# Masked linear attention: two strips of key by query products issued alternately

**Profile.** The page is one execution under the profiler, slowest core; times in us unless marked ns, Lnnn a source line. Parts: engine busy times, 40 slices in busy tenths (PEclk is TensorE's granted clock), DMA queues, the critical chain, the costliest instruction groups (busy, mean ns, idle before and its releaser), DMA issues. The chain is left out here.

```text
span 4643.6 us, 71401 instructions
## 1 busy us (share of the span) xinstructions
PE 3729.9 (80%) x22928; PEld 3052.8 (66%) x22928; DVE 3300.6 (71%) x8998; ACT 2440.0 (53%) x5233; POOL 1527.2 (33%) x3759
## 2 busy tenths in 40 slices
PE   2388999898548888999845888889974688889997
PEld 1267777777436777777733777777863477777785
DVE  5977888882387788888148778888715877788851
ACT  1266666762136666666214666666521556666642
POOL 1354333420134443332014444432201444434210
PEclk8567777767657777777666777767766677776777
DMA  3000000000000000000000000000000000000000
GB/s 102 1 1 4 4 4 2 2 1 3 8 1 1 4 4 3 2 2 2 2 8 1 4 4 1 3 2 2 2 2 8 1 4 4 4 1 3 2 2 3
DMA packets 23924, 24.97 MB, mean 5 GB/s; under 512 B 6278, under 2 KB 22679, under 8 KB 23450
## 3 DMA queue, kind: packets, MB, share of 16 engines
q1 hardware_dynamic: 13198, 12.11, 0.9%
q10 hardware_dynamic: 10252, 7.38, 0.5%
HBM read 15.30 MB, written 4.19 MB: 4 GB/s over the span
## 5 line engine op out<-in xcount | busy, mean ns | idle before, releaser
L867 ACT ACTIVATE signs<-scores,limit 128x256 bf16<-128x256 f32 (+6 forms) x896 | 743.3, 830 | 267.5 <-POOL limit L1021 116.6
L673 PEld LDWEIGHTS ps_o<-v,probs 128*128 128x128 f32 x4608 | 760.8, 251 | 173.6 <-ACT probs L875 103.4
L673 PE MATMUL ps_o<-v,probs 128*128 128x17 f32 x4608 | 792.7, 311 | 98.7 <-ACT probs L875 73.5
L875 ACT ACTIVATE probs<-ring 128x512 f32<-128x512 f32 (+3 forms) x768 | 373.2, 486 | 800.0 <-PE ring L652 763.6
L1201 DVE MAX8 tops<-rest 128x8 f32<-128x256 f32 (+6 forms) x896 | 741.9, 828 | 31.2
L1021 POOL TENSOR_SCALAR limit<-sums,step_size,limit 128x1 f32<-128x1 f32 x448 | 206.8, 462 | 1227.5 <-ACT signs L867 1227.5
L651 PE MATMUL ring<-qT,kT 128*128 128x128 bf16 x2304 | 424.4, 264 | 110.4 <-issue 107.0
L652 PE MATMUL ring<-identb,drop 128*128 128x128 bf16 x2304 | 428.0, 266 | 0.0
L867 ACT ACTIVATE signs<-scores,first_limit 128x256 bf16<-128x256 f32 (+6 forms) x448 | 371.1, 828 | 105.6 <-DVE scores L1150 56.1
L622 PE MATMUL sring<-kT,qT 96*128 96x512 bf16 (+3 forms) x768 | 265.7, 407 | 193.2 <-DVE scores L1150 189.7
L1150 DVE TENSOR_SCALAR_CACHE_REDUCE scores<-sring 128x512 f32<-128x512 f32 (+3 forms) x768 | 400.6, 545 | 10.1 <-PE sring L625 4.9
(11 more groups left out here) (194 smaller groups left out, 7316.3 us busy)
## 6 DMA issues: line engine op xcount, KB each, us to landing
w<-in_W ACTq DMA_DIRECT2D x2, 2048.0 KB, 11.1
X<-in_x SPq DMA_DIRECT2D x32, 128.0 KB, 2.1
out<-X SPq DMA_DIRECT2D x32, 128.0 KB, 1.7
down_rows<-in_W_con ACTq DMA_DIRECT2D x1, 1024.0 KB, 6.0
up_rows<-in_W_expT SPq DMA_DIRECT2D x1, 1024.0 KB, 11.5
w_qkv<-in_WqkvT SPq DMA_DIRECT2D x1, 768.0 KB
down_tree<-in_down_tree ACTq DMA_DIRECT2D x1, 512.0 KB
up_tree<-in_up_tree SPq DMA_DIRECT2D x1, 512.0 KB
```

What stands on the lines that cost most here:

```text
L673: last = nc.tensor.matmul(ps_o[:, h, :], probs[:, pv[0] % NP, j * P:(j + 1) * P], k["v0"][:, kt, h, :], start=(kt == 0), stop=(kt == t))
L867: nc.scalar.activation(signs[:, 0:width], scores[:, n % NS, 0:width], ACT.Sign, bias=at, scale=-1.0, accum_out=sums[:, n % NR, j:j + 1]).t ...
L875: nc.scalar.activation(probs[:, ex[0] % NP, 0:cw], ps[:, 0:cw], ACT.Exp, scale=1.0 / SCALE)\
```

**Old kernel.**

| what | value |
|---|---|
| median of three runs | 4650.68 us |
| profiled execution, its own time | 4645.2 us |
| profiled execution, span | 4643.6 us |
| TensorE busy with products | 3729.9 us (80%) |
| TensorE busy with weight loads | 3052.8 us (66%) |
| VectorE busy | 3300.6 us (71%) |
| ScalarE busy | 2440.0 us (53%) |
| GpSimd busy | 1527.2 us (33%) |
| mean granted TensorE clock | 0.711 |

**Computes.**

```python
q = (jax.nn.elu(q) + 1.0 + FEAT_EPS) / jnp.sqrt(jnp.asarray(E, q.dtype))
k = jax.nn.elu(k) + 1.0 + FEAT_EPS
kv = jnp.einsum('blhe,blhf->blhef', k, v)
kv_cumsum = jnp.cumsum(kv, axis=1)
k_cumsum = jnp.cumsum(k, axis=1)
num = jnp.einsum('blhe,blhef->blhf', q, kv_cumsum)
den = jnp.einsum('blhe,blhe->blh', q, k_cumsum)[..., None] + FEAT_EPS
out = (num / den).reshape(B, L, D)
```

**Patch.** In stages 10 and 11 both banks are taken first, and the loop over the four products is put outside the loop over the two strips. Products then go strip 0, strip 1, strip 0, strip 1 and so on, each strip into its own bank as before. Each bank is signalled by its strip's fourth product. The number of products, their shapes and their operands stay.

```diff
                     pe.wait_ge(s["emptied"], qk1_items[0])
 
-                    for a in ((0, 1) if r == 10 else (2, 3)):
-                        ps = dbank()
-                        at = slice(a * PAD, a * PAD + DH)
-                        for g in range(NG):
+                    pair = (0, 1) if r == 10 else (2, 3)
+                    banks = [dbank() for a in pair]
+                    for g in range(NG):
+                        for a, ps in zip(pair, banks):
+                            at = slice(a * PAD, a * PAD + DH)
                             last = nc.tensor.matmul(ps[:, g * P:(g + 1) * P], kT1[at, g, :], qT1[at, g, :], start=True, stop=True)
-                        last.then_inc(s["dfilled"], 1)
+                            if g == NG - 1:
+                                last.then_inc(s["dfilled"], 1)
                     att_item[0] = ditems[0]
```

**Predicted.** TensorE was taken to bound the kernel, with 11.9 of 14.7% in the chain of waits. Savings of 26% of 150 us, 39 us, were cut to 27 us for other waits, giving 4624 us, 4596 to 4653 in 8 of 10.

**Effect.** About level: a run takes 0.23% more time than it did.

| | before | after |
|---|---|---|
| median of 15 runs each | 4647.87 us | 4658.32 us |
| ratio, 95% interval | | 1.0023 [1.0015, 1.0031] |
| profiled execution, its own time | 4645.2 us | 4656.83 us |
| its span | 4643.6 us | 4655.3 us |
| mean granted clock | 0.711 | 0.703 |

The account below looks back on a forecast made before the run.

Parts of the forecast that it names:

- More than half of this line's time sets the end: Changed TensorE line: 0.8% of the last pass's span, some 150 us over four alike passes; over half sets the end.
- Products in different strips overlap: TensorE stage: no product is removed; time is saved only where neighbouring products overlap more by sitting in different strips.
- One switch of strips saves 0.16 us; six more take 1.0 us off 3.62 us: TensorE stage at 1.2 GHz: seven strip switches instead of one save 1.0 us of 3.62 us; half that at 2.4 GHz.
- 15 steps of 0.21 us: TensorE weight loads: 3.15 us at one per 0.21 us, against 3.0 us seen; basis for 0.16 us per switch.
- The first bank is complete about 2.4 us after the stage begins, and VectorE gains about 0.4 us: VectorE masks: first bank later, second earlier; two 0.69 us masks from about 2.5 us end at 3.9, not 4.35 us.
- Strongest way to the other side: f32 weight loads gain nothing at repeated switches; VectorE's masks end 0.5 us later per stage, 4666 us; slower had chance 0.11.
- 27 us gained: Whole kernel: 26% of 150 us is 39 us, cut to 27 us for other waits in head work, giving 4624 us.

**Why the prediction was wrong.**

The change was expected to gain 27 us and the kernel became 10 us slower (4658.32 against 4647.87 us). The main cause: the changed kernel takes both PSUM banks before its first product. The ring has two banks, and the one that the second strip needs holds the far count, a one-element result that TensorE makes for each attention head, until VectorE copies it out at the start of its next slot (its work for one head). The first strip used to run under that wait. Now both strips run behind it, and VectorE's mask of the first strip, which used to run while the second was computed, comes after both. Taking both banks first, with the strips still one after the other, made the kernel 0.92% slower [0.77%, 1.08%], about 43 us of 4654.29. The alternation gives back about 32 us of it (across two sets of runs), and 0.23% is left.

Point by point:

- *More than half of this line's time sets the end.* The changed line held 0.8% of the span in the chain of waits before and 0.6% after. TensorE's product time fell by 55.7 us and the kernel got slower, because VectorE's path to the second mask grew. The share of a line in the chain says what its time is worth only while what it waits for stays the same.
- *Products in different strips overlap.* Right in mechanism. At a granted clock of 0.50 (1.2 GHz) an alternating pair takes 2.08 us and a serial one without a wait inside 3.06 us. A single strip's eight passes (two for each f32 product) take 2.07 us there (the row below, from the kernel before), so the second strip rides along free. At 2.4 GHz (granted clock 1.00) the commonest durations are 1.16 us alternating and 1.71 us serial.

```profile
281.78 2.07 PE L713 MATMUL dring<-qT,kT 16*128 16x128 f32 x8
```

- *One switch of strips saves 0.16 us; six more take 1.0 us off 3.62 us.* This was read from one stage, in which three weight loads are in flight right after the switch and the 16 loads begin within 3.0 us. The overlap is the switch's, but the stage's 3.60 us holds a wait that was not seen: VectorE's copy of the far count began at 277.15 us, and the second strip's loads followed 0.2 us later. With both banks taken first and serial strips, nothing holds the second strip back. Three loads are in flight at the switch there as well, the 16 begin within 2.5 us, and the pair takes 3.06 us (below, this stage's loads; then, one instant right after the switch, with products and loads in flight in brackets):

```profile
L714 PEld LDWEIGHTS dring<-qT,kT x16: 283/328/328, 276.2 to 278.7; 16*128 16x128 f32 x16
```

```profile
277.23:277.24 0.01, 0.01 (x3) 0.01 (x3) 0.50 0.00 0
```

  By the prediction's own working (15 steps of 0.21 us, 3.15 us, less 2.5 us) the one switch is worth about 0.65 us, an estimate, and not 0.16. Alternating then takes 1.0 us off 3.06 us. That this equals the predicted 1.0 us is luck, since the step and the stage that it came from were both misread. Had the loads been traced to VectorE's copy, the dependence that decides the case would have been in view.
- *The first bank is complete about 2.4 us after the stage begins, and VectorE gains about 0.4 us.* This is the step that failed. The duration was near (2.08 us), but the begin of the stage was taken as fixed. It moved from 1.63 us ahead of VectorE's copy (median) to 0.29 us behind it. So the products end 2.37 us after the copy where they ended at 2.27. The first mask, which used to run during the second strip, now comes after both, and the second mask ends at 3.66 us in place of 3.00. VectorE loses 0.7 us in each of two slots of a tile (24 tiles), and gets 0.6 us back in the next slot, where it waits for TensorE anyway.
- *Strongest way to the other side.* It named the right form, a first mask that comes late, with 0.5 us per stage, but tied it to strips that don't overlap. They do overlap; the late first mask came from the bank. With nothing changed but the hand-over of the first bank, moved to the end of the second strip, the kernel took 4666.48 us against 4654.29, 0.25% slower [0.16%, 0.34%]: that delay alone is as large as the measured outcome.
- *27 us gained.* Where the wait is away, the gain is there: with a third bank in this ring (and one fewer in another) the alternating order took 4697.41 us and the serial one 4751.38, 54 us less. So alternating does gain time where both banks are free. The size does not carry over to the kernel of the prediction, as the missing bank in the other ring made the serial kernel 97 us slower first.

The lower clock of the profiled runs (0.703 for 0.711) is no property of alternating: with a third bank the serial and the alternating kernel both showed 0.690, and serial strips with only a late hand-over showed a median of 0.703. But the clock is not without weight. Fifteen runs of the kernel before, timed with these experiments, spread from 4650.28 to 4659.65 us at 0.709 to 0.702, mostly longer where the clock was lower. How much of the measured 10 us goes over the clock was not separated.

The Trainium skill, *TensorEngine Tiling (Array Packing)*, section "Gotcha 1: PSUM Pressure", says that row tiling raises the pressure on PSUM, different row tiles writing to different banks. In this kernel each strip has a bank of its own in either order, and no run puts two strips into one bank. What alternating adds is that both banks are held from the first product on; with serial strips the runs price that at 43 us. The Trainium skill, *TensorE: Matmul & The Clock Gate*, section "Part 3: Packing small matmuls — row/col tiling", says that products in different row groups run at the same time; the trace agrees, with 16 passes in 2.08 us where eight of one strip take 2.07.

**What to carry to other kernels.**

When a change takes several buffers of a ring at once, count who else holds a slot at that moment, and find what releases the last one: work that used to run under that wait moves behind it. Before a duration is read from a stage, look in the other engines' timeline for a release in the middle of it: here 3.60 us held a wait, and without it the same products took 3.06 us. Two small products in different row groups are worth alternating (2.08 for 3.06 us here) where both banks are free ahead of time, and the first consumer isn't meant to work while the second is produced.

**What the runs showed of the hardware.**

Not expected: the serial order already overlaps much of its one switch of strips. Two strips of eight passes of 2.07 us each take 3.06 to 3.09 us together when nothing holds the second back (granted clock 0.50), so about 1.0 us of the second strip runs during the first. About half of that is what passes do within one strip too: there a pass takes 0.42 us and the next begins 0.21 us after it began, and sixteen at that pace would take about 3.6 us (an estimate: 15 x 0.21 + 0.42). The alternating order takes 2.08 us, a second strip at no cost. Weight loads of f32 are not much shorter than the products here (328 and 416 ns median in one alternating stage), and they overlap between the strips as well:

```profile
L714 PEld LDWEIGHTS dring<-qT,kT x16: 281/328/328, 275.1 to 276.5; 16*128 16x128 f32 x16
L714 PE MATMUL dring<-qT,kT x16: 416/416/575, 275.1 to 276.7; 16*128 16x128 f32 x16
```

Sixteen loads begin within 1.4 us. With serial strips and no wait they begin within 2.5 us, and within 3.0 us in a stage of the kernel before, which holds a wait.
